# Mask and row maximum taken from the broadcast row in PSUM, leaky slope as a parametric ReLU, ELU with one exponential, loop unrolled

**Profile.** One profiled execution on the slowest core, in us unless ns is written; L12 is line 12 of the kernel. 1 busy time (PEld: TensorE's weight loads), 2 busy tenths in 40 slices (PEclk: granted clock), 3 DMA queues, 4 the chain that ended last, 5 costly groups with the idle time before them and its releaser, 6 DMA issues.

```text
span 1638.4 us, 26697 instructions
## 1 busy us (share of the span) xinstructions
PE 1424.5 (87%) x8888; PEld 1222.5 (75%) x8888; DVE 1342.7 (82%) x2670; ACT 1099.5 (67%) x1902; POOL 673.4 (41%) x556
## 2 busy tenths in 40 slices
PE   3788989989898998989899898989989898998674
PEld 2677777878787787877778787777878787787564
DVE  7677898897979889797988979888897988888533
ACT  5667767676676767667677766767776676776331
POOL 1334454443434444343544434354443435444311
PEclk9889999999999999999999999999999999999877
DMA  5000000000000000000000000000000000000000
GB/s 173 1 14 2 13 14 14 26 13 26 13 13 13 13 26 13 23 15 13 13 13 26 13 17 22 13 13 13 26 13 16 23 13 13 1 27 1 26 22 17
DMA packets 30104, 31.70 MB, mean 19 GB/s; under 512 B 1265, under 2 KB 28913, under 8 KB 30065
## 3 DMA queue, kind: packets, MB, share of 16 engines
q1 hardware_dynamic: 30064, 31.20, 5.9%
HBM read 22.81 MB, written 8.39 MB: 19 GB/s over the span
## 4 chain that ended last, share of the span: by engine, by line
PE 33%; DVE 30%; issue 21%; POOL 6%; ACT 4%; DVEq 1%; POOLq 0%; ACTq 0%
DVE score L988 6%; DVE score L992 5%; POOL score L1273 5%; PE ps_gen L330 4%; PE ps_gen L332 4%; PE ps_gen L331 4%; PE ps_gen L512 4%; DVE probT L937 4%; PE ps_z L330 3%; PE ps_turn L369 3%; PE ps_z L332 3%; PE ps_z L331 3%; DVE value L937 2%; DVE y L1084 2%; DVE bn L942 2%
## 5 line engine op out<-in xcount | busy, mean ns | idle before, releaser
L1273 POOL TENSOR_SCALAR score<-score,rinv 128x512 f32<-128x512 f32 x320 | 318.4, 1012 | 282.1 <-DVE rinv L1003 282.1
L988 DVE SCALAR_TENSOR_TENSOR score<-score 128x512 f32<-128x512 f32 x320 | 309.4, 1006 | 4.5 <-ACT score L693 3.7
L659 ACT ACTIVATE probT<-ps_turn 128x512 fp32r<-128x512 f32 x320 | 188.1, 593 | 173.1 <-PE ps_turn L369 122.5
L369 PE MATMUL ps_turn<-ident,score 128*128 128x128 f32 x1280 | 192.7, 286 | 105.7 <-POOL score L1273 88.5
L369 PEld LDWEIGHTS ps_turn<-ident,score 128*128 128x128 f32 x1280 | 157.4, 147 | 143.2 <-POOL score L1273 49.7
L992 DVE CUSTOM_DVE_ANT_0 score<-score,mask 128x512 f32<-128x512 f32 x320 | 260.4, 848 | 0.0
L1286 POOL TENSOR_TENSOR zT<-elu,zT 128x1024 fp32r<-128x1024 f32 x64 | 159.7, 2495 | 234.8 <-ACT zT L659 234.8
L937 DVE TENSOR_TENSOR probT<-ps_turn,probT 128x512 fp32r<-128x512 f32 x320 | 217.7, 684 | 43.7 <-ACT probT L659 40.4
L712 ACT ACTIVATE score<-score,negmax 128x512 f32<-128x512 f32 x320 | 227.2, 715 | 20.9 <-DVE negmax L996 20.9
L330 PE MATMUL ps_z<-probT,value 128*128 128x512 f32 x512 | 216.8, 423 | 12.3 <-DVE elu L1018 9.7
L332 PE MATMUL ps_z<-probT,value 128*128 128x512 f32 x512 | 203.2, 397 | 0.0
(11 more groups left out here) (144 smaller groups left out, 3497.2 us busy)
## 6 DMA issues: line engine op xcount, KB each, us to landing
xin<-in_x SPq DMA_DIRECT2D x16, 512.0 KB, 3.5
xres<-in_x SPq DMA_DIRECT2D x16, 512.0 KB, 3.5
out<-h1f SPq DMA_DIRECT2D x16, 512.0 KB, 2.9
score<-in_L_gnn_W_heads SPq DMA_DIRECT2D x2, 512.0 KB, 5.7
score<-in_adj SPq DMA_DIRECT2D x1, 1024.0 KB, 10.9
score<-in_L_gnn_W_out SPq DMA_DIRECT2D x1, 1024.0 KB, 13.4
elu<-in_L_gnn_a_heads SPq DMA_DIRECT2D x1, 512.0 KB, 7.6
h1f<-in_L_gnn_a_heads SPq DMA_DIRECT2D x1, 512.0 KB, 8.7
```

Source lines behind the costliest of these rows:

```text
L369: last = nc.tensor.transpose(ps_turn[:, c % 2, i * P:(i + 1) * P], p[:, i, c * P:(c + 1) * P], ident[:, :])
L659: return nc.scalar.activation(dst, src, ACT.Copy)
L988: stt(out=tile[:, i, :], in0=tile[:, i, :], scalar=SLOPE, in1=tile[:, i, :], op0=ALU.mult, op1=ALU.max).then_inc(leaky_ready, 1)
L1273: nc.gpsimd.tensor_scalar(p, p, rinv[:, s, i:i + 1], 1.0, ALU.mult, ALU.mult).then_inc(probs_ready, 1)
```

**Timings so far.**

- time, median of 3 runs (lowest to highest): 1639.67 us (1634.96 to 1640.42)
- span of the profiled execution: 1638.4 us
- TensorE (PE) busy: 1424.5 us, 87%
- VectorE (DVE) busy: 1342.7 us, 82%
- ScalarE (ACT) busy: 1099.5 us, 67%
- GpSimd (POOL) busy: 673.4 us, 41%
- chain that ended last, by engine: PE 33%, DVE 30%, issue 21%, POOL 6%, ACT 4%
- mean of a small VectorE operation (`negmax`, 128x4): 224 ns, 80 times
- `result` (L1106), 16 times: first at 293.8 us, last at 1633.8 us

**Task.**

```python
e = f1[:, :, :, None] + f2[:, :, None, :]          # own part of the row + part of the neighbour
e = jnp.where(e > 0, e, LEAKY_ALPHA * e)           # slope 0.01
e = jnp.where(adj[None, None] > 0, e, NEG_INF)
attn = jax.nn.softmax(e, axis=-1)                  # 512 x 512
h = jax.nn.elu(jnp.einsum('bhnm,bhmo->bhno', attn, Wh))
```

**Modification.** VectorE adds the mask to the broadcast row straight from PSUM and takes the row maximum there, before f1 and the slope are applied. ScalarE then applies f1 (as bias) and the slope 0.01 in one parametric ReLU over the score tile in place. The number subtracted in the exponential is computed from the maximum, f1 and the slope by two instructions on 128x4 tiles (`shift`). The mask value becomes -2^100, which bfloat16 and the slope leave finite and large. In the ELU the ScalarE pass `Relu(-z)` is dropped: the exponential reads z from PSUM, and VectorE has two instructions where it had one. The hardware loop becomes straight code with constant semaphore values. The banks, the buffers and the order of the work stay, but the broadcast bank is now read by VectorE instead of ScalarE.

```diff
-MASKED = -1e30
+MASKED = -2.0 ** 100
...
             def turn(t, slot, c):
...
                     if has_unit(t, slot + 1):
-                        pe.wait_ge(logits_ready, 4 * (n + 1))
+                        pe.wait_ge(masked_ready, 4 * (n + 1))
...
-            def logits(t, slot, tiles=range(NT)):
+            def leaky(t, slot, tiles=range(NT)):
...
                 for i in tiles:
+                    act.wait_ge(masked_ready, 4 * (n - 1) + i + 1)
+                    p = score[SCORE_BUFFER[s]][:, i, :]
                     bias = f_out[:, 0, i:i + 1] if head is None else f1[:, i, head:head + 1]
-                    nc.scalar.activation(score[SCORE_BUFFER[s]][:, i, :], bcast, ACT.Identity, bias=bias)\
-                        .then_inc(logits_ready, 1)
+                    nc.scalar.activation(p, p, ACT.Prelu, bias=bias, alpha=SLOPE).then_inc(leaky_ready, 1)
...
             def exps(t, slot, tiles=range(NT)):
...
                 for i in tiles:
+                    act.wait_ge(leaky_ready, 4 * (n - 1) + i + 1)
...
-            def elu_relu(t, slot):
+            def elu_exp(t, slot):
...
-                nc.scalar.activation(elu[:, :], ps_z[:, :, :].rearrange("p a b -> p (a b)"), ACT.Relu,
-                                     scale=-1.0).then_inc(z_relu, 1)
...
-                nc.scalar.activation(elu[:, :], elu[:, :], ACT.Exp, scale=-1.0).then_inc(z_exp, 1)
+                nc.scalar.activation(elu[:, :], ps_z[:, :, :].rearrange("p a b -> p (a b)"), ACT.Exp)\
+                    .then_inc(z_exp, 1)
...
             def masks(t, slot, tiles):
...
+                if tiles[0] == 0:
+                    dve.wait_ge(bcast_ready, n)
+                    wait(dve, turned, 4 * same_score_before(t, slot))
                 for i in tiles:
-                    dve.wait_ge(logits_ready, 4 * (n - 1) + i + 1)
-                    stt(out=tile[:, i, :], in0=tile[:, i, :], scalar=SLOPE, in1=tile[:, i, :], op0=ALU.mult,
-                        op1=ALU.max).then_inc(leaky_ready, 1)
-                for i in tiles:
-                    wait_apart(dve, leaky_ready, 4 * (n - 1) + i + 1, ident_ready)
-                    ttr(out=tile[:, i, :], in0=tile[:, i, :], in1=mask[:, i, :], scale=1.0, scalar=LOWEST,
+                    ttr(out=tile[:, i, :], in0=bcast, in1=mask[:, i, :], scale=1.0, scalar=LOWEST,
                         op0=ALU.add, op1=ALU.max, accum_out=rowmax[:, s, i:i + 1]).then_inc(masked_ready, 1)
-                if i == NT - 1:
-                    dve.wait_ge(masked_ready, 4 * n)
-                    ts(negmax[:, s, :], rowmax[:, s, :], -1.0, None, ALU.mult).then_inc(negmax_ready, 1)
+
+            def shift(t, slot):
...
+                own = f_out[:, 0, :] if head is None else f1[:, :, head]
+                stt(out=rowmax[:, s, :], in0=rowmax[:, s, :], scalar=-1.0, in1=own, op0=ALU.mult,
+                    op1=ALU.subtract).then_inc(shift_ready, 1)
+                dve.wait_ge(shift_ready, n)
+                stt(out=negmax[:, s, :], in0=rowmax[:, s, :], scalar=SLOPE, in1=rowmax[:, s, :], op0=ALU.mult,
+                    op1=ALU.min).then_inc(negmax_ready, 1)
...
             def elu_last(t, slot):
...
-                stt(out=elu[:, :], in0=elu[:, :], scalar=-1.0, in1=flat(ps_z[:, :, :]), op0=ALU.add,
-                    op1=ALU.max).then_inc(elu_ready, 1)
+                ts(elu[:, :], elu[:, :], 1.0, -1.0, ALU.min, ALU.add).then_inc(z_low, 1)
+                dve.wait_ge(z_low, n)
+                tt(elu[:, :], flat(ps_z[:, :, :]), elu[:, :], ALU.max).then_inc(elu_ready, 1)
...
             def steps(eng, step, drain=None):
...
-        for t in range(FIRST_STEP, LOOP_FROM):
-            step(t)
-        with eng.Fori(LOOP_FROM, B - 2) as t:
-            step(t)
-        for t in range(B - 2, B):
+        for t in range(FIRST_STEP, B):
             step(t)
```

More of the change, by code:

```diff
@@ L57 @@
 OUT_SLOT = 2
-FIRST_STEP, LOOP_FROM = -1, 2
+FIRST_STEP = -1
 class Tally:
@@ L73, in after @@
         at = names.index(name) + 1
[L74 to L78, removed]
+        before = sum(self._has(s, n) for s in range(FIRST_STEP, t) for n in names)
+        return before + sum(self._has(t, n) for n in names[:at])
 def build(nc, x, adj, W_heads, a_heads, W_out, a_out, w1, b1, w2, b2, gamma, beta, L1_W, L1_b, out):
@@ L99, in exists @@
     def exists(t, offset):
-        return not isinstance(t, int) or 0 <= t + offset < B
+        return 0 <= t + offset < B
     def does_h0(t, ahead):
-        return ahead == (isinstance(t, int) and t == FIRST_STEP) and exists(t, 1)
+        return ahead == (t == FIRST_STEP) and exists(t, 1)
     def has_unit(t, slot):
@@ L111, in has_unit, with same_score_before @@
         return exists(t, UNIT_BATCH[slot])
+    def same_score_before(t, slot):
+        for back in range(1, SLOTS + 1):
+            if SCORE_BUFFER[(slot - back) % SLOTS] == SCORE_BUFFER[slot % SLOTS]:
+                s = slot - back
+                return unit_no(t, s)
+        return 0
     def wait(eng, sem, value):
-        if not isinstance(value, int) or value > 0:
+        if value > 0:
             eng.wait_ge(sem, value)
[L118 to L125, removed]
-    def steps(eng, step, drain=None):
-        for t in range(FIRST_STEP, LOOP_FROM):
-            step(t)
-        with eng.Fori(LOOP_FROM, B - 2) as t:
-            step(t)
-        for t in range(B - 2, B):
+    def steps(eng, step, drain=None):
+        for t in range(FIRST_STEP, B):
             step(t)
@@ L154, in no_heads @@
         def no_heads(t):
-            return isinstance(t, int) and t >= B
+            return t >= B
         def dh_bank(t):
@@ L238, in build @@
         bcast_ready = sem("bcast_ready")
-        logits_ready, leaky_ready, masked_ready = sem("logits_ready"), sem("leaky_ready"), sem("masked_ready")
+        masked_ready, leaky_ready, shift_ready = sem("masked_ready"), sem("leaky_ready"), sem("shift_ready")
         negmax_ready, exp_done, rinv_ready, probs_ready = (
@@ L242, in build @@
         turned, turned_hi, turned_lo, chunk_used = sem("turned"), sem("turned_hi"), sem("turned_lo"), sem("chunk_used")
-        z_ready, z_relu, z_exp, elu_ready, z_hi, z_lo = (
-            sem("z_ready"), sem("z_relu"), sem("z_exp"), sem("elu_ready"), sem("z_hi"), sem("z_lo"))
+        z_exp, z_low, elu_ready, z_hi, z_lo = (
+            sem("z_exp"), sem("z_low"), sem("elu_ready"), sem("z_hi"), sem("z_lo"))
         acc_used, acc_hi, acc_lo, fout_ready, fdiag_ready = (
@@ L335, in halves, with gen_claim @@
                 return ap_of(0), ap_of(1)
-            def gen_claim(t, use, apart=False):
+            def gen_claim(t, use):
                 names = list(GEN_USES)
@@ L344, in gen_claim @@
                         s, at = s - 1, len(names) - 1
-                    if isinstance(s, int) and s < FIRST_STEP:
+                    if s < FIRST_STEP:
                         return
@@ L351, in gen_claim @@
                     pe.wait_ge(out_ready, s - 1)
-                elif apart:
-                    wait_apart(pe, gen_evacuated, GEN_EVAC.after(s, before), ident_ready)
                 else:
@@ L447, in f1_columns @@
                     return
-                gen_claim(t, "f1", apart=True)
+                gen_claim(t, "f1")
                 for i in range(NT):
@@ L463, in broadcast @@
                     wait(pe, turned_lo, 4 * before)
-                    wait(pe, logits_ready, 4 * (n - 1))
+                    wait(pe, masked_ready, 4 * (n - 1))
                 head = HEAD_OF[slot % SLOTS]
@@ L566, in step @@
             def step(t):
-                if isinstance(t, int) and t == FIRST_STEP + 1:
+                if t == FIRST_STEP + 1:
                     pe.wait_ge(halves_lo, HALVES)
@@ L682, in logits @@
                 if tiles[0] == 0:
-                    act.wait_ge(bcast_ready, n)
-                    if isinstance(t, int) and t == FIRST_STEP and slot == 6:
-                        act.wait_ge(halves_lo, 3)
                     if head is None:
@@ L689, in logits @@
                         act.wait_ge(gen_evacuated, GEN_EVAC.after(t, "f1"))
-                    wait(act, turned, 4 * same_score_before(t, slot))
                 for i in tiles:
+                    act.wait_ge(masked_ready, 4 * (n - 1) + i + 1)
+                    p = score[SCORE_BUFFER[s]][:, i, :]
                     bias = f_out[:, 0, i:i + 1] if head is None else f1[:, i, head:head + 1]
-                    nc.scalar.activation(score[SCORE_BUFFER[s]][:, i, :], bcast, ACT.Identity, bias=bias)\
-                        .then_inc(logits_ready, 1)
[L696 to L702, removed]
+                    nc.scalar.activation(p, p, ACT.Prelu, bias=bias, alpha=SLOPE).then_inc(leaky_ready, 1)
             def exps(t, slot, tiles=range(NT)):
@@ L831, in later_weights @@
             def later_weights(t):
-                if isinstance(t, int) and t == FIRST_STEP:
+                if t == FIRST_STEP:
                     split_hi(3, HALVES)
@@ L840, in step @@
```

(65 more changed lines are left out.)

**After the run.** Faster: a run takes 7.6% less time than it did.

The changed kernel takes 1513.52 us (median of 4 runs, 1513.08 to 1513.92); the kernel before took 1639.63 us in the same comparison. The ratio is 0.9236, with a 95% interval of 0.9223 to 0.9249: 7.6% faster, about 126 us.

What follows compares the result with a forecast made beforehand. TensorE's idle time, set by VectorE's chain of small jobs, was taken as all that could be won: 1638 us less about 90 idle and 10 of stretched matmuls gives about 1538 us, range 1490 to 1590.

Steps and rivals of the forecast that it cites:

- TensorE is fed too late: Steady stretch: TensorE busy 92 of 100 us; VectorE's chain of small jobs from broadcast to probabilities decides its next unit.
- one wait of TensorE, for the normalised scores: TensorE's longest sum of waits, 88.5 us, standing behind mask, maximum and exponential.
- 290 forecast: Net busy time taken off VectorE, about 290 us, to near 1050.
- the second ELU instruction: Added on VectorE: 80 times about 0.61 us, or 49 us.
- three quarters: Share of VectorE's gain expected to become idle time there, TensorE then being the limit.
- The sum: Kernel time: 1638 less 100 gives about 1538 us, from less TensorE idle time and fewer stretched matmuls.
- TensorE's idle time: About 214 us, some 50 to 60 of it start and drain; of the remaining 155 perhaps 90 go.
- matmuls stretched behind waits: On TensorE, some 10 us more to be won beyond its idle time.
- another 50 us off VectorE: Mask pass read from PSUM falls from 848 ns to about 0.69 us, saving another 50 us on VectorE.
- The ELU: ScalarE loses the ReLU, 81.7 us; VectorE gains a second instruction, 49 us.
- unrolling gives nothing: Writing out the loop brings no gain, since TensorE is as busy behind the loop as inside it.
- The way to the other side: ScalarE reloads a table between parametric ReLU and exponential several times a unit: about 1720 us; chance of any slowdown 0.07.

**Why the prediction was right, and where its terms were off.**

The main cause is one VectorE pass less. The slope pass (320 times 1006 ns, 309.4 us on VectorE) stood between broadcast and probabilities. With that pass alone moved into ScalarE's copy, in a kernel otherwise as before but for its written-out loop, the time fell to 1502.95 us (ratio 0.9178, where the whole change has 0.9236), and a step from 95.5 to 86.5 us. The rest of the change together gains nothing on top of that. One rival is that the pass cost time by stretching GpSimd's passes over SBUF. It does not carry the gain: the slope moved alone left GpSimd's normalising pass at 890 ns, and taking that down to 727 ns, with the mask read from PSUM in a new order, brought nothing more. And a VectorE pass added to the changed kernel with a source in PSUM, which left GpSimd's pass at 731 ns, cost some 190 us (1707.1 us, ratio 1.0394 against 0.9236).

**That TensorE is fed too late, and that VectorE's queue decides when, was right; which wait it would be was right only in part.** The forecast named one wait of TensorE, for the normalised scores. It fell from 88.5 to 29.1 us with the change and to 49.8 us with the slope pass moved alone. But with the slope pass moved alone this is 38.7 of the 97 us of idle time that TensorE lost; its waits for other work of VectorE (the low parts of the transposed probabilities and of the values, and the ELU) gave 47.8 us, falling from 52.2 to 4.4. With the whole change these fell to 17.4. TensorE came to be busy 96.5 of 100 us with the change and 98 with the slope moved alone. VectorE lost 1342.7 - 1071.5 = 271 us of busy time against 290 forecast; the second ELU instruction, at 0.69 us instead of 0.61, is 6 of the 19 us. The time fell by 126, so somewhat more than half of what VectorE gained ended as its own idle time. The forecast said three quarters, though by its own sum it was 190 of 290 us, two thirds.

**The sum was 1538 us, 25 us too high, by one term.** TensorE's idle time fell by 92.5 us where the sum had 90. But its busy time fell by 34.6 us where the sum had about 10 for matmuls stretched behind waits. That term was too small, and the traces point to the clock, which the forecast did not name. Windows of the kernel before around one wait (stretch, length, busy us and instructions of PE, PEld, DVE, ACT and POOL, then the granted clock, the DMA share and GB/s):

```profile
995.00:999.00 4.00, 4.00 (x30) 3.46 (x28) 4.00 (x10) 1.92 (x5) 1.96 (x2) 1.00 0.00 0
999.00:1002.40 3.40, 0.08 (x1) 0.00 (x0) 3.33 (x7) 1.80 (x3) 3.40 (x4) 0.96 0.00 0
1002.40:1005.60 3.20, 2.93 (x14) 2.96 (x15) 2.67 (x11) 1.73 (x3) 1.04 (x2) 0.51 0.00 0
1005.60:1008.00 2.40, 2.40 (x23) 2.40 (x22) 1.67 (x2) 0.33 (x2) 0.00 (x0) 1.00 0.00 0
```

TensorE worked at the full 2.4 GHz, stood idle for 3.6 us (999.08 to 1002.67), and was then granted the lower level, 1.2 GHz, for most of the next 3.2 us (0.51 on average): the matmuls of one kind started 0.21 us apart there, and 0.12 us apart once the clock was back. So a wait of 3.6 us cost about 5. Over the execution the mean granted clock rose from 0.963 to 0.980, which is 1638.4 x 0.037 - 1511.3 x 0.020 = 30 us less lost to the slower clock. That is an estimate from above, since part of the slow clock falls on stretches in which TensorE was idle; counted over its busy stretches alone the traces give 40.4 us before and 14.7 after, 26 less. That is the size of the missing 25, and leaves 9 for the term that the sum had at 10. In three kernels with a VectorE pass of 128x512 added for every mask tile, which took 1707 to 1815 us, the mean clock was 0.921 to 0.942.

**That the mask pass read from PSUM takes another 50 us off VectorE was right, and it was worth nothing in time.** The pass did fall from 848 to 683 ns. But the kernel with this part and the old ELU took 1505.65 us (ratio 0.9149 to 0.9180) and the one with the slope pass moved alone 1502.95 us (0.9161 to 0.9196). TensorE was the limit by then, and the new order may have a price: ScalarE now waits 167.6 us for VectorE, where it used to go ahead of it. How much of that wait reaches the time was not measured apart.

**The ELU was counted as a saving on ScalarE and a charge on VectorE, without an effect of its own.** With the old ELU put back the changed kernel takes 1505.65 us instead of 1513.52: the trade costs about 8 us, and 12 by the ratios. ScalarE, busy 74 us of 100, was not short of time, and the second VectorE instruction stands on the way to TensorE's next multiplication: TensorE's wait for the ELU is 9.0 us with it and 5.4 without. The rest of the 8 us has no shown cause.

**That unrolling gives nothing was nearly right.** The loop written out alone brought 0.3% (ratio 0.9971, 0.9961 to 0.9982).

**The way to the other side, a function table reloaded between slope and exponential, did not come.** The 1720 us given for it had no row behind it. The changed kernel has one table load in all:

```profile
L714 ACT ACT_TABLE_LOAD x1 | 1.3, 1283 | 0.7 <-PEq L1320 0.7
```

The parametric ReLU took 712 ns beside 714 for the exponential. The Trainium skill, in "ScalarE activation tables: per-element evaluation and per-set limits" (section "What a function is on this engine"), says that two functions of one set need no switch, that two of different sets are one load of 1283 ns apart, and that with the same operands the instruction costs the same whichever table is read. The trace agrees: its one load took 1283 ns, and the two functions took the same.

**What to carry to other kernels.**

When several engines are 70 to 90% busy, look for the engine whose queue decides when the limiting one is fed, take passes off it, and expect the gain to stop where the limiting engine is full: here the one pass moved to ScalarE, into an instruction that was there anyway, brought all of it. List the limiting engine's waits for everything that this queue makes, and not the longest alone: here the others together gave more. Price a long wait of TensorE with the half-speed stretch behind it (3.6 us cost about 5). Once an engine is full, test each further part by itself: of two more savings, one (83 us less on VectorE, by reading the mask pass from PSUM) brought nothing and one (a ScalarE pass traded for a VectorE instruction) cost about 8 us.

**What the runs showed of the hardware.**

A VectorE pass with two sources in SBUF and a GpSimd pass over SBUF did not go side by side; the times read as if one waited for the whole of the other. VectorE passes of 128x512 that take 0.65 to 0.69 us took up to 2.9, and a pair of them 3.47 us beside a 2.38 us GpSimd subtraction, while passes with a source in PSUM kept to 0.66 to 0.69 us at all times. The Trainium skill bears on this in "SBUF — State Buffer" (section "Who interferes with whom"): two SBUF inputs contend with a GpSimd instruction that reads SBUF, and at most one SBUF input, outside VectorE's two-port modes, does not. The trace agrees. What I had not expected is the size: two kernels that differ only in where an added VectorE pass reads one of its sources took 1814.5 us (both in SBUF) and 1707.1 us (one in PSUM), 107 us apart. Nor had I expected how little the contention can matter: the kernel with the slope pass moved alone, with its mask pass stretched to 1030 ns, took 1502.95 us, no longer than the one that reads the mask pass from PSUM in a new order (1505.65 us, intervals of the ratios overlapping).
